# A new order of the tridiagonalisation step, and its row form also for the last 127 steps

### What does this kernel compute?

```python
def _L2_gnn_ref(features, A, W1, b1, W2, b2):
    deg = jnp.sum(A, axis=0) + jnp.sum(A, axis=1) - jnp.diagonal(A)
    d_inv_sqrt = jnp.where(deg > 0, jax.lax.rsqrt(deg), 0.0)
    L = jnp.diag(deg) - A
    L_norm = d_inv_sqrt[:, None] * L * d_inv_sqrt[None, :]
    _, U = jnp.linalg.eigh(L_norm)
    agg = jnp.einsum('mn,bnd->bmd', U.T, features)
    h = jax.nn.relu(agg @ W1 + b1)
    out = h @ W2 + b2
    return jnp.einsum('nm,bmd->bnd', U, out)
...
x = _layernorm(x + _L0_gnn_ref(...)); x = _layernorm(x + _L1_gnn_ref(...))
x = _layernorm(x + _L2_gnn_ref(...)); x = _layernorm(x + _L3_gnn_ref(...))
```

### What was edited?

In the row form, the squares of `a` are summed by ScalarE (it was VectorE), which also copies `a` into `v_col` and later replaces one tile column of it; the matmul that adds the squares up moves into or behind the row matmuls; the `pick` matmul, from which VectorE takes the sign, goes ahead of the `bank[1]` products; VectorE's correction product and its sum are split into two halves with the norm's operations between them; the inverses come ahead of QX, and GpSimd makes `v_low`. `ROWS` = 1 gives the last 127 steps this form too. The fills get shorter for four and three live tiles, and those behind the inner products go. The column form's branches stay in the text, but no step takes them.

```diff
-        FILL_T = ((512,), (512,), (512,), (512,))
-        FILL_END = ((), (), (256,), (320,))
-        ROWS = 2
+        FILL_T = ((256,), (320,), (512,), (512,))
+        FILL_END = ((), (), (), ())
+        ROWS = 1
...
+        squares = slot(4, SLOT)[:, 3 * N:3 * N + T]
...
                 h = slice(ph, T)
                 e.wait_ge(h_a, n)
                 e.tensor_tensor(a_low[:, h], PW[:, h, 0, 0], below[:, h, n], ALU.mult).then_inc(h_am, 1)
+                if k == 0:
+                    e.wait_ge(h_keep, 1 + blk)
+                e.wait_ge(h_rec, n)
+                if by_rows(ph):
+                    e.wait_ge(h_am, 2 * n - 1)
+                    e.tensor_scalar(v_low[:, h], a_low[:, h], RN, RC, ALU.mult, ALU.mult).then_inc(h_am, 1)
+                    e.wait_ge(h_qs, 2 * n)
+                else:
+                    e.wait_ge(h_qs, 2 * n - 1)
+                e.tensor_scalar(PW[:, h, 0, 1 + k], v_col[:, h], RC, None, ALU.mult).then_inc(h_v, 1)
+                e.tensor_copy(cT[:, j:n], RC)
                 if n < NH:
 
                     e.wait_ge(h_q, n)
                     nx = slice((n + 1) // P, T)
                     e.tensor_copy(PW[:, nx, 1, 0], eye[:, nx, n + 1]).then_inc(h_e, 1)
-                if k == 0:
-                    e.wait_ge(h_keep, 1 + blk)
                 if n == NH - NH % NBLK:
                     e.memset(PW[:, T - 1, :, NBLK], 0.0)
-                e.wait_ge(h_rec, n)
-                e.tensor_copy(cT[:, j:n], RC)
-                if not by_rows(ph):
...
 
             return n - 1 - n // NBLK
 
-        def turned(n):
...
-
-            return inner(n) - inner(FIRST)
+        def parts(n):
+
+            return 2 * inner(n) if n <= FIRST else inner(FIRST) + inner(n)
 
         def house_scalar(e):
             for j, n, ph, k, par, last, blk in steps():
+                if n > 1:
+                    e.wait_ge(h_v, j)
+                    e.wait_ge(h_w, j)
                 if by_rows(ph):
+                    e.wait_ge(h_a, n)
+                    e.activation(squares[:, ph:T], PW[:, ph:T, 0, 0], ACT.Square, accum_out=AC).then_inc(h_sq, 1)
+                    e.activation(v_col[:, ph:T], PW[:, ph:T, 0, 0], ACT.Copy)
+                    e.wait_ge(h_dot, n)
+                    e.activation(ROOT, early[:, 0:1], ACT.Sqrt, bias=tiny[:, :]).then_inc(h_root, 1)
                     e.wait_ge(h_rows, n)
                     e.activation(rowsum, rows[:, 0:P], ACT.Copy).then_inc(h_qs, 1)
-                e.wait_ge(h_dot, n)
-                aa = early[:, 0:1] if by_rows(ph) else square[:, 0:1]
-                e.activation(ROOT, aa, ACT.Sqrt, bias=tiny[:, :]).then_inc(h_root, 1)
-                if not by_rows(ph):
-                    if n > FIRST + 1:
-                        e.wait_ge(h_v, j)
+                    e.wait_ge(h_nb, n)
+                    e.activation(v_col[:, ph:ph + 1], eye[:, ph, n:n + 1], ACT.Identity, scale=nEp[:, n:n + 1],
+                                 bias=PW[:, ph, 0, 0:1]).then_inc(h_qs, 1)
+                else:
+                    e.wait_ge(h_dot, n)
+                    e.activation(ROOT, square[:, 0:1], ACT.Sqrt, bias=tiny[:, :]).then_inc(h_root, 1)
                     e.wait_ge(h_nb, n)
                     e.activation(v_col[:, ph:T], eye[:, ph:T, n], ACT.Identity, scale=nEp[:, n:n + 1],
                                  bias=PW[:, ph, 0, 0:1]).then_inc(h_qs, 1)
...
                         for g in live:
                             mm = e.matmul(rows[32 * (g - ph):32 * (g - ph) + 32, 0:P], PW[:, kt, 0, 0:1].to_broadcast([P, 32]),
                                           X[:, kt, g * P:(g + 1) * P], start=(kt == ph), stop=(kt == T - 1))
+                        if kt == max(T - 2, ph + 1) and kt < T - 1:
+                            e.wait_ge(h_sq, n)
+                            matmul_wide(e, early, ones[:, :], AC, start=True, stop=True).then_inc(h_dot, 1)
                     mm.then_inc(h_rows, 1)
-                    e.wait_ge(h_sq, n)
-                    matmul_wide(e, early, ones[:, :], AC, start=True, stop=True).then_inc(h_dot, 1)
+                    if ph + 2 >= T:
+                        e.wait_ge(h_sq, n)
+                        matmul_wide(e, early, ones[:, :], AC, start=True, stop=True).then_inc(h_dot, 1)
                     if k:
                         e.wait_ge(h_w, j)
                         e.wait_ge(h_v, j)
-                        for t in live:
-                            matmul_wide(e, bank[1], a_of(t), PW[:, t, :, 0:1 + k], start=(t == ph), stop=(t == T - 1))
                     matmul_wide(e, pick, eye[:, ph, n:n + 1].to_broadcast([P, P]), PW[:, ph, :, 0:1 + k],
                                 start=True, stop=True).then_inc(h_al, 1)
-                    x_n, r = wide(X[:, ph:T, n])
+                    if k:
+                        for t in live:
+                            mm = matmul_wide(e, bank[1], a_of(t), PW[:, t, :, 0:1 + k], start=(t == ph), stop=(t == T - 1))
+                        mm.then_inc(h_t, 1)
+                    x_n, r = wide(X[:, ph:T, n], P // 2)
                     e.matmul(many[:, 1, 0:r, ph:T], ident[:, :], x_n, start=True, stop=True)
-                    e.wait_ge(h_qs, n)
-                    firsts, r = wide(ident[:, :].rearrange("p (t c) -> p t c", t=T)[:, 0:T - ph, 0])
+                    e.wait_ge(h_qs, 2 * n - 1)
+                    firsts, r = wide(ident[:, :].rearrange("p (t c) -> p t c", t=T)[:, 0:T - ph, 0], P // 2)
                     e.matmul(many[:, 0, 0:r, ph:T], rowsum, firsts, start=True, stop=True).then_inc(h_q, 1)
...
-                if not by_rows(ph):
-                    e.wait_ge(h_qs, 2 * n - FIRST - 1)
+                e.wait_ge(h_qs, 2 * n if by_rows(ph) else 2 * n - 1)
...
-            def lengths(e, n):
-
-                h = slice(n // P, T)
-                if by_rows(n // P):
-                    e.wait_ge(h_a, n)
-                    e.scalar_tensor_tensor(out=v_low[:, h], in0=PW[:, h, 0, 0], scalar=1.0, in1=PW[:, h, 0, 0], op0=ALU.mult,
-                                           op1=ALU.mult, accum_out=AC).then_inc(h_sq, 1)
-
...
-            def reflector(e, n, h, NB):
-                e.wait_ge(h_nb, n)
-                e.scalar_tensor_tensor(out=v_col[:, h], in0=eye[:, h, n], scalar=NB, in1=PW[:, h, 0, 0], op0=ALU.mult, op1=ALU.add)
...
-            lengths(e, 1)
             for j, n, ph, k, par, last, blk in steps():
...
                 if by_rows(ph):
+                    sign(e, n, alpha)
+                    if k:
+                        e.tensor_tensor(both[:, 1].rearrange("p t c k -> p c t k"),
+                                        apart(k)[:, :, 1:1 + k].unsqueeze(2).to_broadcast([P, 2, live, k]),
+                                        PW[:, h, ::-1, 1:1 + k].rearrange("p t c k -> p c t k"), ALU.mult).then_inc(h_prod, 1)
                     e.wait_ge(h_root, n)
                     excess(e, n, early[:, 0:1])
-                    sign(e, n, alpha)
+                    norm(e, n, NB)
                     if k:
-                        for x in range(2):
-                            mm = e.tensor_tensor(both[:, x].rearrange("p t c k -> p c t k"),
-                                                 (half(0, k), apart(k))[x][:, :, 1:1 + k].unsqueeze(2).to_broadcast([P, 2, live, k]),
-                                                 PW[:, h, ::-1, 1:1 + k].rearrange("p t c k -> p c t k"), ALU.mult)
-                        mm.then_inc(h_prod, 1)
-                    norm(e, n, NB)
+                        e.wait_ge(h_prod, parts(n) - 1)
+                        e.tensor_reduce(corr[:, 1, h], take[:, 1], AX.X, ALU.add).then_inc(h_corr, 1)
+                    scales(e, n, alpha, NB)
+                    if k:
+                        e.wait_ge(h_t, inner(n))
+                        e.tensor_tensor(both[:, 0].rearrange("p t c k -> p c t k"),
+                                        half(0, k)[:, :, 1:1 + k].unsqueeze(2).to_broadcast([P, 2, live, k]),
+                                        PW[:, h, ::-1, 1:1 + k].rearrange("p t c k -> p c t k"), ALU.mult).then_inc(h_prod, 1)
+                    inverses(e, n)
+                    if k:
+                        e.wait_ge(h_prod, parts(n))
+                        e.tensor_reduce(corr[:, 0, h], take[:, 0], AX.X, ALU.add).then_inc(h_corr, 1)
                 else:
                     sign(e, n, alpha)
                     excess(e, n, pick[:, 0:1])
                     norm(e, n, NB)
                     if k:
-                        e.wait_ge(h_t, turned(n))
+                        e.wait_ge(h_t, inner(n))
                         e.tensor_tensor(both[:, :, 0], halves(k)[:, :, :, 1:1 + k],
                                         PW[:, ph, ::-1, 1:1 + k].unsqueeze(1).to_broadcast([P, 2, 2, k]), ALU.mult).then_inc(h_prod, 1)
                     scales(e, n, alpha, NB)
-                if k:
-                    e.wait_ge(h_prod, inner(n))
```

(42 more changed lines are left out.)

### What did one profiled run look like?

How to read it: one execution, slowest core, us unless ns; L and a number is a source line. 1 busy time by engine, 2 the same in 40 slices (tenths; PEclk the granted TensorE clock), 3 DMA queues, 4 the chain that set the end, 5 groups by cost and what they waited for, 6 DMA issues and landing times. The chain is left out here.

```text
span 5772.6 us, 89756 instructions
## 1 busy us (share of the span) xinstructions
PE 3923.1 (68%) x26262; PEld 2485.3 (43%) x26262; DVE 3944.8 (68%) x22022; ACT 962.8 (17%) x2425; POOL 692.4 (12%) x3141
## 2 busy tenths in 40 slices
PE   6378898888888888888899899800000004778887
PEld 2166676656555555555544444400000003444444
DVE  3555555566666666666689999999998894235545
ACT  1110000001101111122222122100000000116555
POOL 0012121222222222233300000000000000000000
PEclk9689999999999999999999999955555556988887
DMA  1000000000000000000000000000000000000000
GB/s 38 29 4 1 2 2 1 2 1 1 1 1 1 1 1 1 1 1 1 1 1 1 1 1 1 1 1 1 1 0 1 1 7 0 3 2 8 5 7 10
DMA packets 30011, 20.92 MB, mean 4 GB/s; under 512 B 2672, under 2 KB 28784, under 8 KB 29552
## 3 DMA queue, kind: packets, MB, share of 16 engines
q1 hardware_dynamic: 29552, 15.80, 0.9%
HBM read 11.61 MB, written 4.19 MB: 3 GB/s over the span
## 5 line engine op out<-in xcount | busy, mean ns | idle before, releaser
L1825 PE MATMUL bank<-stats,ones 128*128 128x1 f32 x2 | 0.6, 348 | 1053.3 <-DVE stats L1153 1053.3
L273 PE MATMUL bank<-below,ones 128*128 128x512 f32 (+2 forms) x1530 | 689.9, 532 | 0.0
L200 PEld LDWEIGHTS bank<-QX,v_col 128*128 128x128 f32 x2550 | 322.1, 188 | 662.4 <-DVE QX L466 662.4
L200 PE MATMUL bank<-QX,v_col 128*128 128x128 f32 x2550 | 419.5, 294 | 241.7 <-DVE QX L466 239.7
L855 PE MATMUL bank<-junk,fm 128*128 128x512 f32 x1024 | 460.3, 592 | 0.0
L1825 PEld LDWEIGHTS bank<-stats,ones 128*128 128x128 f32 x2 | 0.5, 313 | 1053.5 <-issue 1053.5
L200 PE MATMUL bank<-PW 128*128 128x128 f32 (+13 forms) x2978 | 425.0, 277 | 0.0
L249 ACT ACTIVATE arena<-bank 128x128 f32<-128x128 f32 x383 | 106.3, 278 | 1809.9 <-PE bank L287 1809.9
L287 PE MATMUL bank<-X,PW 128*32 128x128 f32 x7392 | 329.6, 278 | 111.4 <-DVE PW L484 98.1
L386 DVE RECIPROCAL sc<-bank 128x1 f32<-128x1 f32 x510 | 84.7, 166 | 466.4 <-ACT sc L252 466.4
L200 PEld LDWEIGHTS bank<-PW 128*128 128x128 f32 x2978 | 372.8, 190 | 42.5 <-DVE PW L484 41.8
(11 more groups left out here) (434 smaller groups left out, 8483.9 us busy)
## 6 DMA issues: line engine op xcount, KB each, us to landing
xs<-in_x SPq DMA_DIRECT2D x32, 256.0 KB, 3.0
out_dram<-arena SPq DMA_DIRECT2D x16, 256.0 KB, 2.3
adj<-in_adj SPq DMA_DIRECT2D x1, 1024.0 KB, 5.8
junk<-in_level_masks SPq DMA_DIRECT2D x1, 896.0 KB, 4.5
arena<-in_L_gnn_alpha_train SPq DMA_DIRECT2D x1, 256.0 KB, 2.7
arena<-in_L_gnn_b SPq DMA_DIRECT2D x4, 64.0 KB, 5.6
arena<-in_L_gnn_W SPq DMA_DIRECT2D x1, 192.0 KB, 2.3
w1raw<-in_L_gnn_W SPq DMA_DIRECT2D x1, 128.0 KB, 5.1
```

Source lines behind the costliest of these rows:

```text
L200: return e.matmul(o, weights, m, **kw)
L273: e.matmul(bank[7][:, 0:width], ones[:, :], below[:, 0, 0:width], start=True, stop=True)
```

### What were the times without the change?

| what | value |
|---|---|
| median of 3 runs | 5779.17 us (5778.05 to 5780.2) |
| the profiled execution | 5774.28 us, span 5772.6 us |
| busy share of the span | PE 68%, DVE 68%, ACT 17%, POOL 12% |
| L484 (the next `a`), x510 | first at 320.8 us, last at 2907.9 us |
| L484 in 400 to 800 us (four live tiles) | 63 times in 400 us |
| L484 in 1500 to 1700 us (three) | 37 times in 200 us |
| L484 in 1900 to 2100 us (two) | 42 times in 200 us |
| L484 in 2600 to 2900 us (one) | 27 times in each 100 us |
| granted TensorE clock in these stretches | 1.00 |

### What did the forecast say?

The 510 steps were taken as one serial chain, so a step's change in length passes straight into the time. -13 + 58 + 121 = +166 us gave 5,945 us, range 5,790 to 6,040; slower with 0.78.

### Faster or slower?

The edit cost 5.6% of the run time.

The changed kernel takes 6101.26 us (median of 4 runs, 6100.77 to 6101.83) against 5779.68 us before on the same chip: ratio 1.0556, 95% interval 1.0537 to 1.0574, 322 us slower. The profiled execution took 6101.61 us, its span is 6099.8 us.

What follows compares the result with a forecast made beforehand.

Steps and rivals of the forecast that it cites:

- One live tile: Last 127 steps: sum of squares starts 0.87 us later, split correction adds about 0.1 us; 127 x 0.95 = +121 us.
- The shorter fills lie in PE's slack; I expect the granted clock to stay: TensorE's fills: shortening them was to cost no time and leave the granted clock unchanged; no cost was put in the sum.
- Four live tiles: Steps with four live tiles: sign about 0.7 us earlier, 0.6 us more work behind it; 127 x -0.1 = -13 us.
- The work that moved behind the sign: Four live tiles: root's reciprocal and follower, a second product and a second sum come behind the sign, 0.6 us more.
- Three and two live tiles: Steps with three and two live tiles: +0.15 and +0.3 us a step, 128 x 0.45 = +58 us.
- Less is won and the same is paid: Three and two live tiles: shorter bank[1] products make the earlier pick win less, at the same cost; +58 us.
- The forecast's way to the other side: All 383 row steps: the 0.7 us won at the sign reaches the end; -190 + 121 us, about 5,710 us; faster 0.17.
- ScalarE's squares: Last 127 steps: ScalarE starts 0.60 us after the column, squares in about 0.2 us, reads its accumulator in 0.19 us.

### Why was the prediction wrong: the direction held, the loss was twice the forecast?

The forecast was 5,945 us (range 5,790 to 6,040), 166 us slower; it became 322 us slower. The main cause, measured: the last 127 steps grew from 467.3 to 649.9 us. With the column form put back for them alone, the changed kernel took 5929.7 us, 173 us of the loss gone. The forecast had priced most of that (121 us). What made it 156 us too small are mainly two terms that it put at nothing: the place of one matmul and the clock. The one is the matmul that sums the squares, put between the row matmuls with four and three live tiles: behind them again, the changed kernel took 5989.38 us, 105 us less. The other is the clock, which fell with the shorter fills: with the old fills it took 6051.36 us, 52 us less (second point below). These gains come from separate runs and need not add up with others.

By stretches, the stage lost some 173 us more than forecast: 65 with three live tiles, 62 with one, 33 with four and 13 with two.

- **One live tile: estimated +0.95 us a step, measured +1.44 us (182.6 us over 127 steps).** The mechanism held: in the row form the sum of squares starts later. It splits by measured lengths of the stretch: 467.3 us before, 569.6 us with the row form in the old order, 604.8 us with the new order and the old fills, 649.9 us with the new fills. So the form costs 102 us, the new order 35 us, the lower clock 45 us. The estimate's 121 us covered most of the first two (137 us together); the sum's matmul, estimated at 1.15 us after the new column, came at 1.04 us.
- **"The shorter fills lie in PE's slack; I expect the granted clock to stay": this step failed.** The fills that were taken out lay off the chain, but they held the clock. Without the fill behind the inner products TensorE's granted clock in the last 127 steps was 0.79 instead of 1.00, in turns at 1.2 and 2.4 GHz, and the fill that stayed, two passes of 512 columns, took 2.02 us in one step and 1.08 us in another. At the lower clock that fill comes onto the chain: it stands ahead of the inner products, in 63 of 122 steps it ended after their operand QX was ready, and these steps took 5.30 us against 4.70. The fills alone did not lower it: with the column form put back in these steps and the fills still out, the clock was 0.99. It fell where the row form's longer steps and the missing fills came together. With the old fills put back the clock was 1.00 and the kernel 52 us faster than the changed one. The Trainium skill, "TensorE: Matmul & The Clock Gate", Part 1, says that the throttled state is the default and that activity lifts it; the trace agrees, 0.79 without and 1.00 with the fills behind the inner products.
- **Four live tiles: estimated -0.1 us a step, measured +0.16 us (799.6 to 819.7 us, 126 distances).** The work that moved behind the sign was sized well: 0.6 us estimated, 2.26 - 1.62 = 0.64 us measured. The gain was not: the pick was to bring the sign 0.7 us forward and brought 0.59 us. Missed was the sum's place, a term put at nothing: TensorE stood idle for 0.20 us ahead of the sum's load, began the next row load 0.42 us after it, and stood idle 0.20 us more ahead of the pick. With the sum behind the rows the pick started 0.33 us earlier and this stretch took 781.0 us, 0.15 us a step less than before: without that place the stage gains, as estimated.
- **Three and two live tiles: estimated +0.15 and +0.3 us a step, measured +0.66 and +0.40 us (84 and 52 us).** "Less is won and the same is paid" named the direction, and left out two causes. With three live tiles the sum's place was most of it: behind the rows the stretch took 724.0 us instead of 793.2. A part of that is the sum's wait for ScalarE's squares, with row matmuls still behind it: TensorE stood idle 0.40 us ahead of the sum, and 0.20 us with the squares on VectorE. With two, where the sum stands behind the rows anyway, ScalarE's late squares were half of it: on VectorE again the stretch took 637.5 us instead of 663.2.
- **The forecast's way to the other side**, that the earlier sign reaches the end in all row steps and makes the kernel faster, did not happen as the kernel was written; with four live tiles and the sum behind the rows a part of it is there (18.6 us).
- **ScalarE's squares** were priced in the last 127 steps only, and they cost time everywhere except with four live tiles (28 us with three, 26 with two). With VectorE making them again the whole kernel took 5983.88 us, 119 us less than the changed one; a part of that is the clock, which rose from 0.79 to 0.90 in the last 127 steps.
- Some 34 us stay open. A run with the old pick, correction, squares, fills and sum's place took 120 us more than the kernel before, and the row form in the old order took 86; the moves to ScalarE and GpSimd and the inverses' place are what these two differ by.

### What carries over to other kernels?

In a serial chain of small steps, price an operation that moves to another engine by when its input is ready there and by its accumulator's reading, not by its own duration. Do not set a full-width matmul between matmuls of 32 weight columns to use a gap: count each change of the array's shape as time on TensorE. A fill that lies off the chain may still be what holds the clock, so read the granted clock of a stretch whenever TensorE's work in it changes; and a fill that ends in time at the full clock can end too late at the lower one.

### What did the runs show of the hardware that was not expected?

Here TensorE stands idle for 0.20 us between the last load of a run of 128x32 weights and the first 128x128 one, though nothing is waited for ("issue" in the trace at 601.42 of the changed kernel; the step of the kernel before that was read has it once, at 602.58), and about as much the other way: 0.42 us from the sum's load to the next 32-column one, 0.22 us where a 128-column load followed. The Trainium skill, "TensorEngine Tiling (Array Packing)", Key Properties, says that changing the tiling mode drains TensorE; the trace agrees in that idle time stands at each change, 0.20 us here; that it is a drain is not shown by it.

An ACTIVATE that sums brings a second instruction, the reading of the accumulator: with one live tile both took 0.30 us together (2903.71 to 2904.01 in the changed kernel), of which the reading is 0.19 us. VectorE's reading took 0.08 us, and with the squares both took 0.16 us (2802.70 to 2802.86 in the run with the row form in the old order).
